# The x product of a 64-channel convolution as four 64x64 matmuls in the quarters of the array

## The edit

The x rows of two neighbouring tiles of one batch image are now kept side by side: one tile's two rows lie in 64 partitions (channels) behind each other, the next tile's in the other 64. So one DMA of 64 x 4 KB loads a tile, where two of 64 x 2 KB did. For two tiles at once, four matmuls of 64 x 64 weights go to the four quarters of the array: row half t is the tile, column half g is the row in the tile, and the two tiles' results go to two y banks. They are issued before `spread` on every even tile. The block-diagonal weights are gone. y has four PSUM banks instead of two; variances and spread values have one each instead of two, and the waits follow.

```diff
--- before.py
+++ after.py
@@ -166,7 +166,6 @@
         w_t = sb("w_t", [P, C])
         w_sum = sb("w_sum", [P, 1])
         w_cent = sb("w_cent", [P, C])
-        w_blk = sb("w_blk", [P, 2, C])
         b_rows = sb("b_rows", [P, C])
         b_sum = sb("b_sum", [P, 1])
         b_col = sb("b_col", [P, 1])
@@ -178,7 +177,7 @@
         resid = sb("resid", [MB, 3, L])
         scaled = sb("scaled", [MB, 3, L])
 
-        x_rows = sb("x_rows", [P, 2, B, RG, W])
+        x_rows = sb("x_rows", [P, 2, B, RG // 2, 2, W])
         m_out = sb("m_out", [MB, 2, 3, L])
         m_rows = sb("m_rows", [P, 2, B, RG, L])
         w_rows = sb("w_rows", [P, 2, WCOLS, C])
@@ -282,16 +281,14 @@
             return banks[0:MB, t % 2, 0:3 * P].rearrange("p (s m) -> p s m", s=3)
 
         def y_bank(t):
-            return banks[:, 2 + t % 2, :]
-
-        def v_bank(step):
-            return banks[:, 4 + step % 2, :]
+            return banks[:, 2 + t % 4, :]
+
+        v_bank = banks[:, 6, :]
 
         def z_tile(k):
             return z[:, k // TPS % 2, k % TPS, :]
 
-        def bc_bank(t):
-            return banks[:, 6 + t % 2, :]
+        bc_bank = banks[:, 7, :]
 
 
         @block.sync
@@ -344,9 +341,8 @@
                 low = tile_row(pair) if isinstance(step, int) else first_row(pair)
                 if not (isinstance(step, int) and step < 2):
                     sp.wait_ge(y_done, TPS * step - 2 * TPS + t + 1)
-                for g in range(2):
-                    sp.dma_start(x_rows[g * C:(g + 1) * C, u, b, r, :],
-                                 x[b, :, bass.ds(low + g, 1), :].rearrange("c h w -> c (h w)")).then_inc(xr_landed[u][b], 16)
+                sp.dma_start(x_rows[r % 2 * C:(r % 2 + 1) * C, u, b, r // 2],
+                             x[b, :, bass.ds(low, 2), :]).then_inc(xr_landed[u][b], 16)
 
             def load_m(step, u, b):
 
@@ -493,16 +489,27 @@
                                             start=True, stop=True)
                 last.then_inc(q_done, 1)
 
-            def conv(p, k):
+            def conv_x_ready(p, k):
 
                 u, b, r = k // TPS, k % TPS // RG, k % RG
                 if r == 0:
-                    pe.wait_ge(xr_landed[u][b], 2 * 16 * RG * p + 2 * 16 * RG)
-                if not (isinstance(p, int) and p == 0 and k < 2):
-                    pe.wait_ge(y_copied, 2 * TPS * p + k - 1)
+                    pe.wait_ge(xr_landed[u][b], 16 * RG * p + 16 * RG)
+                if not (isinstance(p, int) and p == 0 and k < 4):
+                    pe.wait_ge(y_copied, 2 * TPS * p + k - 2)
+
+            def conv_x(k):
+
+                u, b, r = k // TPS, k % TPS // RG, k % RG
+                for g in range(2):
+                    for t in range(2):
+                        rows = slice(t * C, (t + 1) * C)
+                        nc.tensor.matmul(y_bank(k + t)[g * C:(g + 1) * C, :], w_cent[rows, :],
+                                         x_rows[rows, u, b, r // 2, g, :],
+                                         start=True, stop=False, skip_group_check=True)
+
+            def up(p, k):
+
                 o = y_bank(k)
-                nc.tensor.matmul(o, w_blk[:].rearrange("p g c -> p (g c)"), x_rows[:, u, b, r, :],
-                                 start=True, stop=False, skip_group_check=True)
                 pe.wait_ge(q_copied, 2 * TPS * p + k + 1)
                 for s, (w0, n) in enumerate(SEG):
                     for part in (q_hi, q_lo):
@@ -514,11 +521,11 @@
 
                 u, v = (k % (2 * TPS)) // TPS, k % TPS // VB
                 pe.wait_ge(ysq_done, 2 * TPS * p + k + VB)
-                if v == 0 and not (isinstance(p, int) and p == 0):
-                    pe.wait_ge(var_done, 2 * p + k // TPS - 1)
+                if v == 0 and not (isinstance(p, int) and p == 0 and k < TPS):
+                    pe.wait_ge(var_done, 2 * p + k // TPS)
                 for t in range(VB):
                     rows = slice(P // VB * t, P // VB * (t + 1))
-                    last = nc.tensor.matmul(v_bank(u)[rows, :], mean_sel[:, v, :], y_sq[:, (k + t) % (2 * VB), :],
+                    last = nc.tensor.matmul(v_bank[rows, :], mean_sel[:, v, :], y_sq[:, (k + t) % (2 * VB), :],
                                             start=(v == 0), stop=(v == TPS // VB - 1))
                 last.then_inc(v_done, 1)
 
@@ -527,9 +534,9 @@
                 u, t = (k % (2 * TPS)) // TPS, k % TPS
                 if t == 0:
                     pe.wait_ge(r_done, 2 * p + k // TPS + 1)
-                if not (first and k < 2):
-                    pe.wait_ge(norm_done, 2 * TPS * p + k - 1)
-                nc.tensor.matmul(bc_bank(k), spread_sel[:, t, :], r_parts[:, u, :],
+                if not (first and k < 1):
+                    pe.wait_ge(norm_done, 2 * TPS * p + k)
+                nc.tensor.matmul(bc_bank, spread_sel[:, t, :], r_parts[:, u, :],
                                  start=True, stop=True).then_inc(bc_done, 1)
 
             def trip(p, first=False, last=False):
@@ -537,11 +544,15 @@
                 for k in range(tiles):
                     if k % VB == 2 and not (first and k == 2):
                         variances(p, k - 2 - VB)
+                    if k % 2 == 0:
+                        conv_x_ready(p, k)
                     if not (last and k == tiles - 1):
                         conv_m(p, k + 1)
+                    if k % 2 == 0:
+                        conv_x(k)
                     if not (first and k < LAG):
                         spread(p, k - LAG, first)
-                    conv(p, k)
+                    up(p, k)
 
             pe.wait_ge(ready, WREADY)
             for bank_user in (h_act, h_dve):
@@ -642,7 +653,7 @@
                 act.wait_ge(v_done, TPS // VB * n + TPS // VB)
                 if not first:
                     act.wait_ge(rstd_done, n)
-                nc.scalar.activation(lvar[:], v_bank(u), ACT.Ln, bias=ln_eps[:]).then_inc(lvar_done, 1)
+                nc.scalar.activation(lvar[:], v_bank, ACT.Ln, bias=ln_eps[:]).then_inc(lvar_done, 1)
                 act.wait_ge(lvar_done, n + 1)
                 nc.scalar.activation(r_try[:], lvar[:], ACT.Exp, scale=-0.5).then_inc(rtry_done, 1)
 
@@ -684,7 +695,6 @@
         def _(dve):
             nc.vector.memset(gate_one[:], GATE_ONE)
             nc.vector.memset(ln_eps[:], LN_EPS)
-            nc.vector.memset(w_blk[:], 0.0)
             nc.vector.memset(zero_row[:], 0.0).then_inc(cleared, 1)
 
             def copy_h(i2, u, q):
@@ -763,12 +773,7 @@
             nc.vector.scalar_tensor_tensor(w_cent[:], w_sum[:].to_broadcast([P, C]), -1.0 / C, w_t[:],
                                            ALU.mult, ALU.add)
             nc.vector.scalar_tensor_tensor(b_cent[:], b_sum[:], -1.0 / C, b_col[:], ALU.mult, ALU.add
-                                           ).then_inc(dve_chain, 1)
-            dve.wait_ge(dve_chain, 2)
-            for g in range(2):
-                half = slice(g * C, (g + 1) * C)
-                last = nc.vector.tensor_copy(w_blk[half, g, :], w_cent[half, :])
-            last.then_inc(ready, 1)
+                                           ).then_inc(ready, 1)
             step(0, 0, before=False)
             step(0, 1)
             step(1, 0)
@@ -812,7 +817,7 @@
                 dve.wait_ge(lvar_done, n + 1)
                 if not first:
                     dve.wait_ge(vr_done, n)
-                nc.vector.tensor_scalar(var[:], v_bank(u), LN_EPS, None, ALU.add).then_inc(var_done, 1)
+                nc.vector.tensor_scalar(var[:], v_bank, LN_EPS, None, ALU.add).then_inc(var_done, 1)
 
             def newton(n, part):
 
@@ -849,7 +854,7 @@
                 if not (isinstance(step, int) and step < 2):
 
                     dve.wait_ge(z_stored[k2 % TPS // RG], 32 * RG * step + 32 * (k2 % RG + 1) - 32 * 2 * RG)
-                nc.vector.tensor_tensor(z_tile(k), bc_bank(k), y[:, k2 // TPS, k2 % TPS, :], ALU.mult).then_inc(norm_done, 1)
+                nc.vector.tensor_tensor(z_tile(k), bc_bank, y[:, k2 // TPS, k2 % TPS, :], ALU.mult).then_inc(norm_done, 1)
 
             def trip(p, first=False, last=False):
                 tiles = TPS if last else 2 * TPS
```

## The computation

```python
aW, dW = _dwt_last(x)
_, u_LH = _dwt_axis(aW, -2)
u_HL, _ = _dwt_axis(dW, -2)
gm = jnp.sqrt(u_LH ** 2 + u_HL ** 2 + 1e-08)
g = 1.0 / (1.0 + gm ** 2 / _K ** 2)
up = lambda t: jax.image.resize(t, (B, C, H, W), method='linear')
u_k = x + up(g * u_LH) + up(g * u_HL)
y = jnp.einsum('bchw,oc->bohw', u_k, conv_w) + conv_b[None, :, None, None]
t = jnp.moveaxis(y, 1, -1)
mu = jnp.mean(t, axis=-1, keepdims=True)
var = jnp.mean((t - mu) ** 2, axis=-1, keepdims=True)
t = (t - mu) / jnp.sqrt(var + _LN_EPS) * ln_w + ln_b
return jnp.moveaxis(jax.nn.relu(t), -1, 1)
```

## Baseline

| | before |
| --- | --- |
| time, median of 3 (us) | 2497.41 (2491.88 to 2500.16) |
| profiled execution: its time / span (us) | 2494.24 / 2492.6 |
| TensorE matmul busy in the span | 2380.4 us (95%) |
| VectorE / ScalarE busy | 2029.9 us (81%) / 1735.7 us (70%) |
| GpSimd busy (issuing stores) | 544.4 us (22%) |
| DMA | 511.92 MB, mean 205 GB/s |
| chain that ended last, by engine | PE 42%; DMA 40%; issue 12% |
| chain that ended last, by line | stores of z 39%; filters L443 and L458 19% each |

### Profiler output for the unedited kernel

The page is one execution under the profiler, slowest core; times in us unless marked ns, Lnnn a source line. Parts: engine busy times, 40 slices in busy tenths (PEclk is TensorE's granted clock), DMA queues, the critical chain, the costliest instruction groups (busy, mean ns, idle before and its releaser), DMA issues.

```text
span 2492.6 us, 66116 instructions
## 1 busy us (share of the span) xinstructions
PE 2380.4 (95%) x19080; PEld 1969.1 (79%) x19080; DVE 2029.9 (81%) x3307; ACT 1735.7 (70%) x2971; POOL 544.4 (22%) x1042
## 2 busy tenths in 40 slices
PE   7999999999999998899999999999999999999994
PEld 7999999999999997577777766667666666666662
DVE  4888888888888888588888887788878888888784
ACT  4777777777777776477777766677666666666663
POOL 0000000000000000033334333334333333333344
PEclk9999999999999998899999999999999999999996
DMA  5556565556656556688888888888788888887775
GB/s 169 171 177 181 170 178 180 170 173 183 172 171 184 173 172 181 164 236 237 234 243 250 237 235 228 229 239 247 231 231 235 227 234 236 230 232 226 229 200 120
DMA packets 260576, 511.92 MB, mean 205 GB/s; under 512 B 44723, under 2 KB 78131, under 8 KB 260555
## 3 DMA queue, kind: packets, MB, share of 16 engines
q1 hardware_dynamic: 210731, 375.55, 55.0%
q0 software_dynamic: 49824, 136.12, 16.6%
HBM read 340.83 MB, written 170.66 MB: 205 GB/s over the span
## 4 chain that ended last, share of the span: by engine, by line
PE 42%; DMA 40%; issue 12%; POOLq 2%; SPq 2%; POOL 1%; DVE 1%; ACT 0%; DVEq 0%; ACTq 0%
DMA out_dram<-z 39%; PE banks L443 19%; PE banks L458 19%; POOLq L413 2%; PE banks L504 2%; PE banks L491 1%; PE banks L509 1%; POOL out_dram L413 1%; SPq L348 1%; DMA m_scratch<-m_out 1%; PE banks L521 0%; PE banks L532 0%; DMA y<-in_x_dram 0%; SPq L325 0%; SPq L310 0%
## 5 line engine op out<-in xcount | busy, mean ns | idle before, releaser
L413 POOL DMA_DIRECT2D out_dram<-z x1038 | 544.2, 525 | 1943.1 <-ACT z L652 1167.2
L652 ACT ACTIVATE z<-z,lnb_col,lnw_col 128x512 f32<-128x512 f32 x520 | 422.6, 814 | 392.3 <-DVE z L852 391.9
L504 PE MATMUL banks<-x_rows,w_blk 128*128 128x512 f32 x1040 | 536.5, 597 | 38.6 <-DVE y L801 38.3
L509 PE MATMUL banks<-up_w,q_hi 88*128 88x170 f32 (+1 forms) x1560 | 567.9, 399 | 0.0
L443 PE MATMUL banks<-bands,y 128*128 128x134 f32 x4096 | 506.2, 281 | 12.7 <-DMA y<-in_x_dram 12.7
L458 PE MATMUL banks<-bands,x_rows 128*88 128x67 f32 x6144 | 499.5, 242 | 0.2 <-ACT z L577 0.2
L443 PEld LDWEIGHTS banks<-bands,y 128*128 128x128 f32 x4096 | 488.0, 191 | 12.9 <-issue 7.6
L458 PEld LDWEIGHTS banks<-bands,x_rows 128*88 128x88 f32 x6144 | 495.5, 158 | 0.4 <-ACT z L577 0.4
L491 PE MATMUL banks<-w_rows,m_rows 128*88 128x128 f32 x3120 | 437.2, 276 | 23.0 <-DMA m_rows<-m_scratch 11.8
L491 PEld LDWEIGHTS banks<-w_rows,m_rows 128*88 128x88 f32 x3120 | 352.2, 157 | 131.4 <-issue 67.5
L808 DVE TENSOR_TENSOR q_lo<-banks,q_hi 88x384 fp32r<-88x384 f32 x520 | 287.4, 553 | 194.3 <-ACT q_hi L631 189.1
(11 more groups left out here) (38 smaller groups left out, 1902.2 us busy)
## 6 DMA issues: line engine op xcount, KB each, us to landing
x_rows<-in_x_dram SPq DMA_DIRECT2D x1040, 128.0 KB, 4.4
out_dram<-z POOLq DMA_DIRECT2D x1038, 128.0 KB, 3.9
y<-in_x_dram SPq DMA_DIRECT2D x128, 1024.0 KB, 5.9
m_rows<-m_scratch SPq DMA_DIRECT2D x260, 259.0 KB, 4.2
m_scratch<-m_out SPq DMA_DIRECT2D x256, 89.0 KB
m_scratch<-m_out SPq DMA_DIRECT2D x128, 43.5 KB
m_scratch<-m_out SPq DMA_DIRECT2D x128, 40.5 KB
x_rows<-in_spread_dram SPq DMA_DIRECT2D x1, 512.0 KB
```

What stands on the lines that cost most here:

```text
L413: pool.dma_start(out[b, :, bass.ds(low + g, 1), :].rearrange("c h w -> c (h w)"), z[g * C:(g + 1) * C, u, t, :]).then_inc(z_stored[b], 32 ...
L504: nc.tensor.matmul(o, w_blk[:].rearrange("p g c -> p (g c)"), x_rows[:, u, b, r, :], start=True, stop=False, skip_group_check=True)
L509: last = nc.tensor.matmul(o[:, w0:w0 + n], part[:, k % 2, s, :], up_w[:, w0:w0 + n], start=False, stop=(s == 2 and part is q_lo), skip_gro ...
L652: nc.scalar.activation(zt, zt, ACT.Relu, scale=lnw_col[:], bias=lnb_col[:]).then_inc(relu_done[k % TPS // RG], 16)
```

## Measured

Change in run time: +0.41%.

The changed kernel takes 2507.9 us (median of 26 runs), the kernel before 2497.55 us in runs beside it: ratio 1.0041, 95% interval 1.0026 to 1.0056. The change is slower by 0.4%. The profiled execution took 2504.61 us, its span 2502.9 us.

A forecast was written before the change was run, and what follows sets the result against it. TensorE was taken to set the pace, with the stores' room limiting the gain: of 172 us saved by the quarters, 115 us counted, so 2497 - 115 is about 2382 us, range 2310 to 2460 us.

The forecast's parts named there:

- TensorE sets the pace: Second stage, 1100 to 2420 us: TensorE is busy 1279 of 1320 us and sets the pace, though not alone.
- The quarters run side by side: x product: quarters overlap, so a pair costs about 1.0 us in place of 1.66; 172 us over 260 pairs.
- the rival that the two row halves of the array take turns: x product: a pair stays 1.66 us, single spread bank adds about 0.1 us a tile; about 2550 us; chance of slower 0.08.
- The stores have 115 us of room: z stores: spare time only where GpSimd waits for ScalarE, 104.5 us of 1320, some 115 us over 65 steps.
- VectorE's idle time, 218 us: Second stage: VectorE, busy 1101 us, leaves 218 us of room, more than the stores, but its statistics come in bursts.
- The spread bank: Before `spread`: with one bank TensorE can no longer run ahead of `normalise`; only the rival sized it, about 0.1 us a tile.
- 4 KB loads relieve the DMA engines: x loads: pieces of 4 KB rather than 2 KB should relieve the DMA engines (share 0.82) somewhat; no time given.

## Review

### Why the prediction was wrong

The prediction was 2382 us, faster by 115; the change is slower by 0.4% (2507.9 beside 2497.55 us). The main cause: two other waits hold the second stage at about the pace that TensorE's own work had before, so a shorter product mostly makes TensorE wait (110 us of 1320 for `normalise`, 2 before). One is the chain of z stores, each of which waits for the one before it of the same image. The other, right under it, is a round trip between ScalarE and VectorE: in steps that no store delays it takes 21.5 us a step of 8 tiles before the change and 21.8 after, and TensorE's own work took 21.4 before. With both loosened (stores that may overlap, the relu one tile later) the changed kernel takes 2398.4 us, 109 less. The kernel before with the same two edits takes 2432.3, so there the quarters with their bank plan pay 34 us. Without these edits they pay nothing, also because the change ties TensorE to VectorE through its single spread bank: the bank plan alone (four banks for y, one each for variances and `spread`) made the kernel before 3.6% slower.

- **TensorE sets the pace: only half right.** It was busy 1279 of 1320 us, but it was one of three limits that lay within a few per cent. A step of 8 tiles took about 22.3 us (473 tiles in 1320 us). TensorE's own work is 21.4 us of that: when the z stores were allowed to overlap, the kernel before took 2432.8 us, with 95% of the chain that ended last on TensorE. The stores came first: letting them overlap, with nothing else, gave 41 us in the changed kernel and 0.6% in the kernel before, on another chip.
- **The quarters run side by side: right, but the saving was put too high.** Two tiles' x product takes 1.02 us in place of 1.66, so the rival that the two row halves of the array take turns is refuted. The prediction made 172 us of it over 260 pairs. But the m products ahead of the quarters now take 0.75 us in place of 0.57, and two whole tiles take 4.27 us of TensorE in place of 4.78: some 130 us in all. The Trainium skill, TensorEngine Tiling (Array Packing), Tiling Modes, says of the small arrays that different tiles can execute weight loads and matmuls in parallel; this trace agrees, with 1.02 us.
- **The stores have 115 us of room: the step that failed first.** The 104.5 us of the window in which GpSimd, which issues the stores, waited for ScalarE were taken as spare time that a faster TensorE would remove. After the change the wait is still 90.4 us: ScalarE's relu waits for VectorE's `normalise` (375 us), and a faster TensorE does not change that. It was not free time either when ScalarE no longer waited: with the relu one tile later, GpSimd's wait for ScalarE fell from 83.9 to 52.8 us of 1100, but its wait for earlier stores rose from 539.9 to 552.4, and the kernel still took 2505.0 us. Of the two edits, only letting the stores overlap gave time by itself.
- **Missed: the round trip.** ScalarE's copy, VectorE's low part and `normalise`, ScalarE's relu and its next copy take 2.46 us a tile, and about 3 in the three tiles of a step that hold VectorE's statistics, in both kernels. The prediction counted VectorE's idle time, 218 us, as room; 154 us of it are waits for ScalarE's copy, inside this circle. Neither engine is full after the change (VectorE 1096, ScalarE 891 us of 1320), and the busy rows don't show it; a wait of ScalarE for `normalise` at every tile (470 of 470) does. The relu one tile later, which cuts the circle, changed nothing by itself (2505.0 us, the stores still hold); the overlapping stores alone gave 2467.0, both together 2398.4: 69 us for an edit that alone gave nothing.
- **The spread bank: right mechanism, too small.** The forecast of 2382 us gave it no term; the rival put 0.1 us a tile on it. In the kernel before, the bank plan alone cost 3.6% (2534.1 beside 2448.4 us), 86 us or 0.17 us a tile: `spread` now waits for the `normalise` of the tile before it, so TensorE can't run ahead of VectorE's burst of statistics. The quarters on top of that plan bring back about 68 us: with them and x loaded in 2 KB pieces the kernel took 2465.8 beside 2450.6 us, on another chip. And with overlapping stores and the later relu TensorE's weight loads for `spread` still wait 157 us of 1100 for `normalise`. The Trainium skill, TensorEngine Tiling (Array Packing), Performance Considerations, says that "Tiling speeds up TensorE but not PSUM evacuation"; here the copy of y takes 740 ns a tile before and after, so the trace agrees. The two banks that y gained were taken from the variances and from `spread`, where TensorE needed its second one to run ahead.
- **4 KB loads relieve the DMA engines: not seen.** Their share of the window went from 0.82 to 0.83: the loads' queue took 52.0% in place of 54.2, the stores' queue 31.5 in place of 27.4. With 2 KB loads put back, the changed kernel was 0.6% (0.4 to 0.8) slower than the kernel before, on another chip, so the load's size is not the cause either way.

Open: how the 0.4% by which the change is slower splits on its own chip. The bank plan's 86 us and the quarters' 68 were measured on two others, where the stores bind less; and the changed kernel has stretches of low clock that the kernel before has not (below). A second spread bank beside the quarters could not be judged: it was tried with loops three times as long, and stalls made that kernel 6% slower.

### What to carry to other kernels

Before a saving on the busiest engine is counted, follow the waits of the other engines around: a round trip in which two engines each wait for the other once a tile sets a pace that no busy share shows, and so does a chain of transfers that wait for one another. When several limits lie within a few per cent, an edit that removes one may give nothing until the others go too (no time that can be told from noise for the later relu alone, 69 us once the stores overlapped). And banks that are taken from a buffer between engines are paid for: price the lost lead separately.

### What was not expected of the hardware

TensorE's clock. In the kernel before, the granted clock is 0.99 or more in all stretches of 20 us between 1100 and 2400 us; in the changed kernel it is below 0.99 in 13 of 65 such stretches. One case: VectorE waits for a store, TensorE for VectorE, and then the clock falls to its lower level (0.5 of 2.4 GHz is 1.2 GHz). The timeline, and two stretches of 2 us:

```profile
1510.68 0.69 DVE L857 TENSOR_TENSOR z<-banks,y 128x512 f32<-128x512 f32 x1 [2.34 <-DMA out_dram<-z]
...
1511.43 0.50 PE L539 MATMUL banks<-r_parts,spread_sel 128*128 128x512 f32 x1 [0.92 <-DVE z L857]
...
1514.61 0.80 PE L539 MATMUL banks<-r_parts,spread_sel 128*128 128x512 f32 x1 [1.38 <-DVE z L857]
...
1517.83 1.99 PE L506 MATMUL banks<-x_rows,w_cent 64*64 64x512 f32 x8
```

```profile
1512.00:1514.00 2.00, 1.23 (x12) 1.01 (x10) 1.92 (x4) 1.97 (x5) 1.55 (x3) 1.00 0.83 232
1514.00:1516.00 2.00, 1.39 (x6) 1.30 (x6) 1.97 (x4) 1.59 (x3) 0.00 (x0) 0.52 0.99 310
```

In the second stretch the granted clock is 0.52, and the x product of a pair then takes 1.99 us instead of 1.09. So here a TensorE that is faster than its suppliers idled and then lost some of its speed. With overlapping stores and the later relu, the changed kernel's clock is full until the last tiles. What these dips cost was not measured by itself.

The changed kernel with two spread banks, three banks of y and the loops of TensorE and VectorE three times as long was 6.2% slower than the kernel before. It has stalls of up to 5.1 us in which the engines wait for nothing in the profile, beside 110 packets on the instruction queues where the changed kernel had one, and a mean granted clock of 0.90 between 1100 and 2200 us. That the longer loops cause the stalls is likely but not shown.
